# Taking out fifteen matmuls with unused results ahead of the first real one

**Profile.** How to read it: one execution, slowest core, us unless ns; L and a number is a source line. 1 busy time by engine, 2 the same in 40 slices (tenths; PEclk the granted TensorE clock), 3 DMA queues, 4 the chain that set the end, 5 groups by cost and what they waited for, 6 DMA issues and landing times.

```text
span 389.3 us, 4499 instructions; the slowest of 8 cores (367.3 to 389.3 us)
## 1 busy us (share of the span) xinstructions
PE 369.2 (95%) x1527; PEld 305.6 (79%) x1527; DVE 322.2 (83%) x561; ACT 222.5 (57%) x342; POOL 84.8 (22%) x65
## 2 busy tenths in 40 slices
PE   0399999999999999999999999999999999999996
PEld 0277888888888888888888888888888888888885
DVE  1789897698996999667837987999999999979952
ACT  0668955664585425543453557568683867566632
POOL 0050632000002991000547424410002000500000
PEclk9998888888888888888899999999999999999999
DMA  8999994100000000000000000523015500721083
GB/s 208 315 335 281 326 297 156 29 0 0 3 0 1 2 0 0 3 0 1 0 2 0 0 2 8 205 89 133 0 47 196 191 0 30 273 88 43 2 296 135
DMA packets 19175, 35.95 MB, mean 92 GB/s; under 512 B 1616, under 2 KB 1872, under 8 KB 19152
## 3 DMA queue, kind: packets, MB, share of 16 engines
q1 hardware_dynamic: 19152, 35.66, 28.2%
HBM read 18.88 MB, written 16.78 MB: 92 GB/s over the span
## 4 chain that ended last, share of the span: by engine, by line
PE 91%; SPq 3%; DMA 3%; ACT 2%; issue 0%; DVE 0%; ACTq 0%
PE acc L531 30%; PE acc L533 30%; PE acc L532 30%; DMA ring<-x 3%; SPq L406 3%; ACT unused_terms L563 1%; ACT early_sums L638 1%; PE acc L546 0%; PE acc L545 0%; PE acc L544 0%; SPq L412 0%; ACT acc L799 0%; DVE ring L1193 0%; ACTq L562 0%; ACTq L559 0%
## 5 line engine op out<-in xcount | busy, mean ns | idle before, releaser
L531 PE MATMUL acc<-x_parts,w_lo 128*128 128x512 f32 x436 | 178.7, 410 | 0.3 <-ACT early_sums L638 0.3
L532 PE MATMUL acc<-x_parts,w_hi 128*128 128x512 f32 x436 | 178.6, 410 | 0.0
L533 PE MATMUL acc<-x_parts,w_hi 128*128 128x512 f32 x436 | 178.6, 410 | 0.0
L959 DVE SCALAR_TENSOR_TENSOR x_parts<-ring,moments,x_parts 128x512 fp32r<-128x512 f32 x104 | 87.1, 864 | 24.3 <-ACT x_parts L584 21.3
L584 ACT ACTIVATE x_parts<-ring,moments 128x512 fp32r<-128x512 f32 x94 | 65.2, 717 | 69.3 <-PE acc L533 55.7
L531 PEld LDWEIGHTS acc<-x_parts,w_lo 128*128 128x128 f32 x436 | 88.1, 202 | 19.2 <-issue 0.8
L533 PEld LDWEIGHTS acc<-x_parts,w_hi 128*128 128x128 f32 x436 | 88.1, 202 | 18.1
L532 PEld LDWEIGHTS acc<-x_parts,w_hi 128*128 128x128 f32 x436 | 88.1, 202 | 18.1
L654 ACT ACTIVATE acc<-acc,bias 128x512 f32<-128x512 f32 x63 | 40.4, 656 | 16.9 <-PE acc L533 15.0
L966 DVE TENSOR_TENSOR ring<-ring,acc 128x512 f32<-128x512 f32 x63 | 41.0, 681 | 10.0 <-ACT acc L654 9.5
L816 DVE BATCH_NORM_STATS2 sum_stats<-ring 128x6 f32<-128x512 f32 x64 | 40.5, 679 | 4.0 <-POOL ring L448 4.0
(11 more groups left out here) (89 smaller groups left out, 316.2 us busy)
## 6 DMA issues: line engine op xcount, KB each, us to landing
ring<-x SPq DMA_DIRECT2D x64, 256.0 KB, 11.6
out<-ring SPq DMA_DIRECT2D x15, 1024.0 KB, 5.1
w_raw<-w SPq DMA_DIRECT2D x8, 256.0 KB, 11.8
out<-ring SPq DMA_DIRECT2D x3, 256.0 KB, 2.1
out<-ring SPq DMA_DIRECT2D x2, 128.0 KB, 1.9
bias<-b SPq DMA_DIRECT2D x1, 4.0 KB, 11.9
```

Source lines behind the costliest of these rows:

```text
L531: pe.matmul(bank, w_of(u, k, o, 1), x_hi(s), start=opens(u, k), stop=False)
L532: pe.matmul(bank, w_of(u, k, o, 0), x_lo(s), start=False, stop=False)
L533: pe.matmul(bank, w_of(u, k, o, 0), x_hi(s), start=False, stop=closes(u, k)).then_inc(steps_done, 1)
L959: dve.scalar_tensor_tensor(x_lo(s), ring[:, k, chunk_of(u)], moments[:, k, 0, 0:1], x_hi(s).bitcast(F32), ALU.add, ALU.subtract).then_inc( ...
```

**Old kernel.**

- time, median of 2 runs: 391.24 us (391.09 to 391.39)
- profiled execution: time, span of its slowest core: 391.08 us, 389.3 us
- PE busy: 369.2 us (95%)
- DVE busy, ACT busy: 322.2 us (83%), 222.5 us (57%)
- the chain that ended last: PE 91%, DMA and its queue 6%, ACT 2%
- granted TensorE clock, median of cores 0 to 3, 4 to 7: 0.922, 1.000
- span, median of cores 0 to 3, 4 to 7: 389.0 us, 367.8 us

**Reference program.**

```python
def _gn(v, G=32, eps=1e-5):
    B_, H_, W_, C_ = v.shape                      # 8, 64, 128, 512
    g = v.reshape(B_, H_, W_, G, C_ // G)
    m = jnp.mean(g, axis=(1, 2, 4), keepdims=True)
    s = jnp.var(g, axis=(1, 2, 4), keepdims=True)
    return ((g - m) / jnp.sqrt(s + eps)).reshape(v.shape)

x = x + jnp.tanh(jnp.einsum('btsd,do->btso', _gn(x), W0) + b0)
x = x + jnp.tanh(jnp.einsum('btsd,do->btso', _gn(x), W1) + b1)
```

**Modification.** The constant, the two semaphores, the fifteen matmuls with their wait, the copy on ScalarE and VectorE's wait ahead of the first low part that is written to the copied slot are gone. Nothing else differs.

```diff
-WARMING = 15
...
-        warm_data = sem("warm_data")
-        warmed = sem("warmed")
...
         @block.tensor
         def _(pe):
-            pe.wait_ge(warm_data, 1)
-            for n in range(WARMING):
-                matmul = pe.matmul(acc[1][KT - 1][:, :], x_lo(KT - 1)[:, 0:P], x_lo(KT - 1), start=True, stop=True)
-            matmul.then_inc(warmed, 1)
             for u, k, o in steps:
...
             sum_input(0, 0)
             sum_input(0, 1)
-            act.activation(x_lo(KT - 1), ring[:, 0, SUMMED[0].start], ACT.Copy).then_inc(warm_data, 1)
             high(0, 0)
...
-                if (u, k) == (3, 0):
-                    dve.wait_ge(warmed, 1)
                 dve.wait_ge(*high_made(u, k))
```

**Estimate beforehand.** The prediction took the chain of statistics, not TensorE, to bound the kernel where the change acts; +2.2 us for the slow beginning less 0.3 for a later wait gave about +1.9 us, 393.1 us, range 391.0 to 394.9 us.

**After the run.** Change in run time: +0.52%.

The kernel without the fifteen matmuls takes 393.20 us (median of 11 executions, 392.89 to 393.78), the kernel before, measured beside it, 391.29 us (10 executions, 390.82 to 392.03). The ratio is 1.0052, with a 95% interval of 1.0039 to 1.0064: slower by about 1.9 us, clear of the noise and well inside 2%.

The account below looks back on a forecast made before the run.

Parts of the forecast that it names:

- That the fifteen cost nothing where they stood: Before the first real matmul: about 6.5 us of TensorE work removed from idle time, start staying at about 23 us.
- The price of the slow beginning: At the first real matmuls: they now pay TensorE's half-pace start, 2 to 3 us, entered in the sum as +2.2 us.
- What a later wait takes back: Before the fourth chunk's matmuls: TensorE's one later wait for another engine, 0.33 us, takes back 0.3 us.
- The lowered clock: Granted clock, 0.81 on core 1 between 80 and 120 us: expected to stay, shifted at most by TensorE's later beginning.
- The way to a time near 371 us: Rival: fewer early matmuls keep the die's clock at 1.0, removing 21.8 us between cores; faster by over 2%: 0.16.

**Why the prediction was right, and what it missed.**

The main cause of the 1.9 us: TensorE, idle since the start, runs its first 8 to 14 matmuls about 0.43 us apart in place of 0.23, and without the fifteen these are matmuls on the path that sets the end. On the slowest core after, that cost 2.81 us (14 steps from 22.66 to 28.65 us, 5.99 us, where 14 steps at the full pace of 0.2274 us are 3.18). It is shown by the timelines and by three runs. With one extra matmul in place of fifteen, and the copy and waits kept, the kernel took 392.79 us, beside 390.72 of the kernel before; with seven that on all cores but one ended next to the first real one, 391.57 us; with all fifteen but 13 us of idleness after them, 393.14 us. What counts is neither the copy, nor the waits, nor that matmuls ran at all, but that TensorE comes to the first real one at full pace. That the forecast of 393.1 us lies within 0.1 us of the measured 393.20 is in part luck: two of its terms were too small, and they have opposite signs.

- **That the fifteen cost nothing where they stood** held. The first real matmul waits for the low weights from VectorE either way: it starts at 22.46 to 23.06 us on the four cores of before with the lowered clock, 22.36 to 22.93 after. Taking 6.5 us of work off TensorE freed no time.
- **The price of the slow beginning**, forecast at 2 to 3 us from fifteen matmuls in 6.54 us, was 1.56 to 2.81 us by core. The forecast read it from one core, where all fifteen were slow, and put 2.2 us in its sum without a reason for that point of its range. 2.2 is the mean of the eight cores, but the slowest core sets the time, and on core 6 it was 2.81. Together with the start of the first real matmul the number of slow steps sets the span after: 389.6 us on core 1 (22.36 us, 8 steps), 391.0 on core 6 (22.66 us, 14 steps). The Trainium skill, page "TensorE: Matmul & The Clock Gate", Part 1, states that the default state is throttled, that activity releases it, and that the same kernel shows 6, 11 or 14 slow matmuls in different runs. This case agrees: 8 to 14 slow steps on eight cores of one execution.
- **What a later wait takes back** was put at 0.3 us, and that was too little as well. The wait for ScalarE, ahead of the matmul at 32.14 us on core 1 before, read 0.33 us, but the step between the starts of the matmuls was 0.76 us there, where its neighbours are 0.26 apart. So about 0.5 us were lost on that core (0.52 beside a step of 0.24), and 0.89 and 1.03 us on two others, which are nearly as slow. After the change all of that is 0. The sum of the forecast, 2.2 less 0.3, came out right because on the new slowest core the price was higher too: 2.81 less 0.07 that the slow beginning had cost before, less 0.40 for a first matmul that happened to start earlier than on the slowest core of before, less 0.52, is 1.8 us, beside 1.7 us between the two profiled spans (391.0 and 389.3) and 1.9 us between the medians.
- **The lowered clock**, forecast to stay and move with the work, did so on the core that sets the time: 0.81 for 161.3 us before and 161.6 us after, 4 us later. Because its length stays the same, moving it is nearly free. The way to a time near 371 us, that fewer early matmuls keep the clock up, did not come about, and the runs point the other way. In eleven executions of the kernel before, 40 of 88 cores had a lowered clock; with seven extra matmuls ahead of the first real one it was 48 of 56, and with one, with none, or with fifteen that ended 13 us ahead it was every core of every execution (32, 96 and 32). The forecast did not foresee this. The medians hardly show it, as one lowered core is enough to set the time, but only the kernel before had executions without any, two of the eleven, at 369.87 and 371.48 us. Why full pace at the first real matmul goes with fewer lowered cores is not shown.

**What to carry to other kernels.**

Matmuls with unused results are worth having where TensorE idles at the start anyway, and only as far as they bring it to the first real one at full pace. Fifteen did so on all eight cores of the kernel before, even where up to 1.8 us of idleness followed them; seven left 1 to 5 slow steps where they ran right up to it and 14 on a core where 1.6 us of idleness followed; and 13 us of idleness undid fifteen. At most about 0.2 us can be won for each real 512-column step that would otherwise run slow (0.43 us in place of 0.23), here 1.9 us of 391. To price such a change, compare the steps between starts of the first matmuls with those a few microseconds later, on every core, since the slowest core sets the time; then subtract the idle gaps that come after, taken as step lengths and not as the wait's own figure. An idle gap of TensorE early in the path is what makes a delay of the start cheaper than it looks.

**What the runs showed of the hardware.**

- The lowered clock lasted about the same stretch everywhere, not as long as the work: 0.81 for 160 to 163 us on every core whose profile showed it, in the kernel before, after, and in all three experiments, and then 1.00 again with TensorE just as busy (108.00 of 108.00 us from 192 to 300 us on core 1 of before). What ends it is not shown. The Trainium skill's page "TensorE: Matmul & The Clock Gate", Part 1, describes a limit of 13/16 of the clock under dense matmuls on several cores of a die, held while the load lasts. The level agrees (0.81); the end does not, and the measurement decides: on core 1 of the kernel before, the clock is back at 1.00 from 191 us on, 198 us before the end, with TensorE busy for 195 of them.
- It need not hold for all cores of a die: with seven extra matmuls, cores 0 and 1 kept a clock of 1.000 and spans of 368.2 and 370.0 us, cores 2 and 3 had 0.922 and 0.923, 388.5 and 389.2 us. In every execution whose cores are on record, cores 0 and 1, 2 and 3, 4 and 5, 6 and 7 had it both or neither.
- The column of the granted clock reads 1.00 during the slow steps at the beginning of a launch (22 to 28 us on core 6 after, at 0.43 us a step), also after a single extra matmul and 5 us of idleness, but 0.50 where the same slow steps come after fifteen matmuls and 13 us of idleness. At the start of a launch the steps between matmuls show the pace, and that column does not.
